# One order list, two kinds of work: where the last pairwise products of two batch tiles stand in a ranking network

### Which function is being tuned?

```python
e = jnp.stack([tbl_f[ids[:, f]] for f in range(27)], axis=1)
z = all pairs i < j of einsum('bnd,bmd->bnm', e, e)
h = jnp.concatenate([z, dense_ctx], axis=1)
h = jnp.maximum(h @ W_top1 + b_top1, 0.0)    # 367 -> 512
h = jnp.maximum(h @ W_top2 + b_top2, 0.0)    # 512 -> 256
y = h @ W_top3                               # 256 -> 1
```

### What was edited?

Both lists change in the same way, from the turn `t10` on. `d7` and `d11`, the last dots of tiles 1 and 2, stood behind the second layer of the tile ahead (`x0`, `x1`) and now stand in front of it. Of the later groups `d8`, `d9`, `d10`, `d12`, `d13` and `d14` each stand one place further ahead among the layers, and so do the turns. At the end, the turn `t15` stands between `d14` and `d15` and no longer ahead of both. No step is added, removed or made in another way.

```diff
-PE_ORDER = """... t9 d6 x0 d7 y0
-             t10 d8 u1 t11 d9 v1 t12 d10 x1 d11 y1 t13 d12 u2 t14 d13 v2 t15 d14 d15 x2 y2 z3""".split()
+PE_ORDER = """... t9 d6 t10 d7 x0
+             d8 y0 t11 u1 d9 v1 d10 t12 d11 x1 d12 y1 t13 u2 d13 t14 v2 d14 t15 d15 x2 y2 z3""".split()
-OUT_ORDER = """... t9 d6 x0 d7 y0
-             t10 d8 u1 t11 d9 v1 t12 d10 x1 d11 y1 t13 d12 u2 t14 d13 v2 t15 d14 d15 x2 y2 z3""".split()
+OUT_ORDER = """... t9 d6 t10 d7 x0
+             d8 y0 t11 u1 d9 v1 d10 t12 d11 x1 d12 y1 t13 u2 d13 t14 v2 d14 t15 d15 x2 y2 z3""".split()
```

More of the change, by code:

```diff
@@ L40 @@
 DENSE_QUAD, DENSE_STEP = 3, STEPS - 1
-PE_ORDER = """p0 t0 p1 t1 h1 t2 p2 t3 h2 p3 t4 h3 t5 p4 t6 r4 t7 d0 d1 s4 d2 d3 t8 d4 u0 d5 v0 t9 d6 x0 d7 y0
-             t10 d8 u1 t11 d9 v1 t12 d10 x1 d11 y1 t13 d12 u2 t14 d13 v2 t15 d14 d15 x2 y2 z3""".split()
-OUT_ORDER = """p0 p1 t0 h1 t1 p2 t2 h2 t3 p3 h3 t4 p4 h4 t5 r4 t6 t7 d0 d1 s4 d2 d3 t8 d4 u0 d5 v0 t9 d6 x0 d7 y0
-             t10 d8 u1 t11 d9 v1 t12 d10 x1 d11 y1 t13 d12 u2 t14 d13 v2 t15 d14 d15 x2 y2 z3""".split()
+PE_ORDER = """p0 t0 p1 t1 h1 t2 p2 t3 h2 p3 t4 h3 t5 p4 t6 r4 t7 d0 d1 s4 d2 d3 t8 d4 u0 d5 v0 t9 d6 t10 d7 x0
+             d8 y0 t11 u1 d9 v1 d10 t12 d11 x1 d12 y1 t13 u2 d13 t14 v2 d14 t15 d15 x2 y2 z3""".split()
+OUT_ORDER = """p0 p1 t0 h1 t1 p2 t2 h2 t3 p3 h3 t4 p4 h4 t5 r4 t6 t7 d0 d1 s4 d2 d3 t8 d4 u0 d5 v0 t9 d6 t10 d7 x0
+             d8 y0 t11 u1 d9 v1 d10 t12 d11 x1 d12 y1 t13 u2 d13 t14 v2 d14 t15 d15 x2 y2 z3""".split()
 TURNS_AMONG_PICKS = 8
```

### Where does the old version spend its time?

How to read it: one execution, slowest core, us unless ns; L and a number is a source line. 1 busy time by engine, 2 the same in 40 slices (tenths; PEclk the granted TensorE clock), 3 DMA queues, 4 the chain that set the end, 5 groups by cost and what they waited for, 6 DMA issues and landing times.

```text
span 119.8 us, 3929 instructions
## 1 busy us (share of the span) xinstructions
PE 107.0 (89%) x1636; PEld 94.4 (79%) x1636; DVE 72.2 (60%) x208; ACT 66.2 (55%) x196; POOL 70.3 (59%) x77
## 2 busy tenths in 40 slices
PE   4999999707999999999995999979999799967992
PEld 4998888506888888899884999869998799847990
DVE  0189869928769947940589744693757935780111
ACT  3946150099179549975689461693726935572002
POOL 6277677768877777777776777767777300000000
PEclk9999999996799999999999999999999999999999
DMA  3999669869737989548121222212212100000000
GB/s 66 279 275 275 120 129 276 171 131 290 151 77 231 220 187 360 175 88 297 51 67 49 60 55 49 66 49 63 52 48 67 52 0 8 5 0 0 5 0 1
DMA packets 5264, 13.62 MB, mean 114 GB/s; under 512 B 1855, under 2 KB 2495, under 8 KB 4618
## 3 DMA queue, kind: packets, MB, share of 16 engines
q1 hardware_dynamic: 2916, 8.39, 25.9%
q0 software_dynamic: 2176, 4.46, 16.1%
q10 hardware_dynamic: 154, 0.51, 1.3%
HBM read 13.36 MB, written 0.00 MB: 112 GB/s over the span
## 4 chain that ended last, share of the span: by engine, by line
PE 64%; DMA 12%; DVE 9%; ACT 9%; issue 3%; SPq 1%; ACTq 0%; DVEq 0%
PE acc_ps L454 20%; PE dots_ps L483 20%; PE dots_ps L570 8%; DMA tab<-in_pick_tables 7%; ACT dots L184 5%; PE turn_ps L551 5%; DMA pick_ids_sb<-in_pick_ids 4%; DVE onehot L313 4%; PE acc_ps L483 3%; PE acc_ps L460 3%; DVE dots L184 3%; PE turn_ps L454 3%; DVE tab_lo L298 2%; PE dots_ps L460 1%; ACT y_sb L358 1%
## 5 line engine op out<-in xcount | busy, mean ns | idle before, releaser
L281 POOL DMA_INDIRECT raw<-in_table,rows_sb x64 | 64.5, 1008 | 19.5 <-issue 19.5
L184 DVE COPY dots<-dots_ps 32x48 f32<-32x48 f32 (+1 forms) x128 | 27.1, 212 | 13.1 <-PE dots_ps L570 11.0
L313 DVE TENSOR_SCALAR onehot<-pick_ids_sb,pick_rows_sb 125x1024 fp32r<-125x1024 int16 x36 | 26.0, 761 | 5.5 <-PE dots_ps L483 4.0
L483 PE MATMUL dots_ps<-onehot,tab_hi 125*128 125x512 f32 (+1 forms) x80 | 29.2, 387 | 0.0
L184 ACT COPY dots<-dots_ps 32x48 f32<-32x48 f32 (+1 forms) x128 | 24.5, 192 | 7.7 <-PE dots_ps L570 6.1
L483 PE MATMUL dots_ps<-onehot,tab_lo 125*128 125x512 f32 (+1 forms) x80 | 27.1, 378 | 0.0
L454 PE MATMUL acc_ps<-dots,tab 128*128 128x128 f32 x196 | 23.6, 278 | 2.2 <-ACT y_sb L358 2.1
L454 PEld LDWEIGHTS acc_ps<-dots,tab 128*128 128x128 f32 x196 | 22.4, 192 | 2.8 <-ACT dots L184 1.6
L366 ACT CAST tab_hi<-tab 125x1024 fp32r<-125x1024 f32 x10 | 10.1, 1046 | 19.5 <-DMA tab<-in_pick_tables 16.3
L483 PEld LDWEIGHTS dots_ps<-onehot,tab_lo 125*128 125x128 f32 x80 | 15.7, 196 | 2.5
L483 PEld LDWEIGHTS dots_ps<-onehot,tab_hi 125*128 125x128 f32 x80 | 15.7, 196 | 2.5
(11 more groups left out here) (40 smaller groups left out, 76.9 us busy)
## 6 DMA issues: line engine op xcount, KB each, us to landing
tab<-in_pick_tables SPq DMA_DIRECT2D x4, 896.0 KB
pick_ids_sb<-in_pick_ids SPq DMA_DIRECT2D x5, 256.0 KB, 5.2
raw<-in_table,rows_sb POOLq DMA_INDIRECT x64, 2.5
tab<-in_w SPq DMA_DIRECT2D x1, 1024.0 KB
tab<-in_w SPq DMA_DIRECT2D x1, 768.0 KB
w_sb<-in_w SPq DMA_DIRECT2D x1, 512.0 KB
tab<-in_pick_tables ACTq DMA_DIRECT2D x1, 448.0 KB
tab<-in_pick_tables SPq DMA_DIRECT2D x1, 448.0 KB
```

The costliest lines, as they stand in the source:

```text
L184: last = engine_copy(dst, src)
L281: pool.indirect_dma_start(raw[:, g % RAW_RING, k, :], None, table, bass.IndirectOffsetOnAxis(rows_sb[:, at:at + 1], 0)).then_inc(last_raw_ ...
L313: nc.vector.tensor_scalar(onehot[0:PICK_K, at % ONEHOT_RING, :], pair_ids(n), pick_rows_sb[0:PICK_K, c:c + 1], None, ALU.is_equal).then_in ...
L483: return nc.tensor.matmul(pair_ps(p, s0)[:, i, s0:s1], part[0:PICK_K, p % TABLE_RING, i, EMBED * c:EMBED * (c + 1)], onehot[0:PICK_K, (p * ...
```

### How fast was the old version?

| | |
|---|---|
| runs | 120.84, 122.56, 122.77 us |
| the profiled execution | 121.63 us, span 119.8 us, mean granted TensorE clock 0.986 |
| TensorE busy | 107.0 us (89%) |
| VectorE busy | 72.2 us (60%) |
| ScalarE busy | 66.2 us (55%) |
| GpSimd busy | 70.3 us (59%) |
| chain that ended last | TensorE 64%, DMA 12%, VectorE 9%, ScalarE 9% |

### What was expected?

TensorE was taken as nearly gapless, waiting only for copies queued in order on ScalarE. Later first layers and last dots put z3 near 110.6 instead of 108.64, 2.0 us in sum: 124.6 us, between 123.1 and 126.1.

### Did it help?

New time over old: 1.0323, so slower.

| | kernel before | changed kernel |
|---|---|---|
| median of 4 executions | 121.80 us (120.84 to 122.77) | 126.57 us (124.43 to 127.19) |
| ratio, 95% interval | | 1.0323 [1.0248, 1.0397] |
| profiled execution, span, granted clock | 121.63 us, 119.8 us, 0.986 | 127.19 us, 125.4 us, 0.959 |

The four executions of the changed kernel were 127.19, 125.95 and 127.19 us at a mean granted clock of 0.959, and 124.43 us at 0.986; the ratio leaves the two longest out, so it is lower than that of the medians.

The account below looks back on a forecast made before the run.

Parts of the forecast that it names:

- step 3: Whole kernel: added waits sum to 2.0 us, giving 124.6 us, between 123.1 and 126.1.
- Step 1: First layers of tiles 1 and 2: ScalarE's copy of y queues longer; starts near 81.2 (was 80.08) and 95.7 (94.54).
- Step 2: End: last dots wait for copies of d14 and t15; about 1.15 us added, after those copies start some 0.8 us later.
- the likeliest case: Whole kernel: time within 2% of the kernel before, chance 0.57, against 0.41 for slower by over 2%.

### Why the time rose by more than was forecast

**Main cause: the order of the copies on ScalarE and VectorE, not TensorE's work.** A small copy that the first layer waits for stood behind eight more copies of dots, and the last dots had to wait until a turn placed ahead of them had been copied out. In the executions compared at an equal mean clock of 0.986, the changed kernel took 123.56 us (median of three) and the kernel before 121.08 us (median of seven), 2.5 us or 2.0% more. The profile has it in one stretch: from the dots of group 6 to the begin of the last tile's first layer it is 34.84 us before and 37.28 us after. Put back in two small edits of the order, this was given back piece by piece: with ScalarE's copy of the third layer's result ahead of the next dots' copies 36.12 us, with the last turn ahead of the dots of group 14 36.30 us, with both 34.76 us, although TensorE still did the other dots in the changed places. The rest of the measured slowdown of 3.2% is put down to TensorE's clock, under step 3.

**Step 1, the copy of y behind one more group of copies: right in its mechanism, small in its size.** The forecast had the first layer of tile 1 begin 1.1 us later, and that of tile 2 1.15 us later in all. Measured from the dots of group 6, they came 1.30 and 1.38 us later. The forecast let ScalarE's three groups of copies run without a pause; the third began after a pause of 0.33 us, since its dots were not yet done. So the delay is that of the dots now listed ahead of y: they end, then ScalarE copies for 1.62 us, then y for 0.37 us, and the first layer begins 0.26 us later. TensorE's wait ahead of the first layer of tile 1 grew by 0.27 us only (0.75 to 1.02), where the forecast let it grow by the dots that moved; a turn now stands ahead of that layer that stood behind it. The Trainium skill's page "PSUM — Partial Sum Buffer", section "Engine vs sequencer instructions", states that ScalarE's queue is strictly first in, first out; the trace agrees: the product y0 was done at 79.29 us, and its copy began at 80.27, behind eight copies that it did not need. The profile named VectorE's copies of the dots as the releaser of that wait. With ScalarE's copy moved ahead alone, the wait was gone, and the first layer began at 80.30 us while VectorE's copies ran until 81.04, so the name was wrong here.

**Step 2, the last turn between the last two groups of dots: right in its mechanism, small in its size.** The forecast had the copies of group 14 start 0.8 us later, and the last tile's layers come another 1.15 us later from there. Measured, it was 0.89 us and 1.55 us (6.68 us from the start of these copies, against 5.13 before). The forecast priced the copies by ScalarE's, 1.64 us for the group and 0.37 us for the turn. VectorE's half took 1.81 and 0.42 us and ended later, at 106.21 instead of 105.94 us, and the last dots began at 106.31. The old wait of 0.93 us ahead of tile 2's third layer, which the forecast's list of waits left out, went; one of 1.84 us ahead of the last dots came.

**Step 3, the sum and the likeliest case: failed.** The forecast was 2.0 us, 124.6 us and a range of 123.1 to 126.1 us, and it thought a slowdown of over 2% less likely than one within 2%. The median was 126.57 us and the ratio 1.0323, which is 125.7 us on the 121.80 us of the kernel before. The waits are 2.44 us instead of 2.0. The other part was no term of the sum: TensorE's clock. In the first profiled execution, of 125.4 us span, the first layer of tile 2 ran partly at 1.2 GHz and took 4.99 us instead of 3.36, and tile 2's second layer, behind the new wait, 3.27 instead of 2.05 us, with 0.3 us more at the third layer: 3.15 us in all. Five of eight executions of the changed kernel had a mean granted clock of 0.959, and took 125.6 to 127.2 us; three kept 0.986 and took 123.6 to 124.4. That 124.6 us lies near the measured times is in part luck. The forecast added its 2.0 us to 122.56 us, while the kernel before has a median of 121.08 us at 0.986; the measured waits on top of that make 123.5 us, which is what the changed kernel took at 0.986 (123.56).

**What the clock had to do with the change** is not settled. The two falls of that profile came behind stretches in which TensorE waited, 0.90 us and 1.84 us. With unread products put into these waits, the waits as long as they were, 9 of 11 executions stayed above 0.97 (3 of 8 without), and their ratios were 1.017 and 1.023. With both edits put back, and so without the added waits, 11 of 12 did; with one of them put back, 5 of 10. But a profiled execution of the changed kernel with the same wait of 1.84 us kept the full level, one with the last turn put back lost it behind waits that the kernel before has too, and one with the waits filled lost it ahead of the changed stretch, behind a pause of 1.94 us. The kernel before was itself below 0.97 in 3 of 26 executions, and it matters where the line is drawn: below 0.986 it was in 19 of 26, the changed kernel in 5 of 8. So the counts below 0.97 speak for the added waits as a part of the cause, without showing it, and whether a fall comes differs from execution to execution. On that the Trainium skill, "TensorE: Matmul & The Clock Gate", "What's actually happening", says that the window of the activity monitor is free-running and does not reset when a kernel starts; that fits with two executions of one kernel that differ by 3.6 us of span, but no run here shows the monitor itself.

### What carries over to other kernels?

When work moves in an order that several engines share, follow the engine that copies results out: a small result that the next stage waits for should be copied ahead of bulk copies that it does not need. Two groups of one kind should not have a step between them whose result must be copied out before the second can start. Count what an added gap on TensorE may cost beyond its own length: here a fall of the clock that followed a gap cost up to 1.6 us a time, in some executions and not in others, so repeat a run before a difference of 2% is read as the work's.

### What was not expected of the hardware?

TensorE's clock fell behind gaps of 0.90 to 1.94 us in stretches that were otherwise mostly busy; behind the same gap of 1.84 us it fell in one execution of a kernel and not in another. The same half of a first layer then took 4.99 us against 3.36 us. The mean clock of an execution does not tell where it fell. The profiled execution with both edits put back, at 0.971, stood longer at the lower level between 25 and 35 us (mean clock 0.55 and 0.77 in the two halves, against 0.79 and 0.87 in the kernel before at 0.986), far ahead of the change. From the dots of group 6 to the last tile's layers it lost nothing.
